# FFN residual: from VectorE's multiply-add to ScalarE's copy and an accumulating DMA

## The chip, the cores and the metric

One Trainium2 chip, 8 cores, each running the same program on its own data (two cores to a sequence). The metric is device time in microseconds of the slowest core.

## What is computed

A macaron layer on x of shape (4, 4096, 1024), float32:

```
x = x + 0.5 * ffn(layernorm(x))
x = x + attn(layernorm(x))
x = x + 0.5 * ffn(layernorm(x))

ffn(x):  h = bit_linear(x, w1)             # 1024 -> 4096; activations rounded to 8 bits per token,
                                           # weights to -1, 0, 1 times one scale
         h = depthwise_conv1d(h), 3 taps along the tokens, + bias
         h = silu(h)
         return bit_linear(h, w2)          # 4096 -> 1024
```

The last product of each FFN is rescaled per token (the activation scale times the weight scale times 0.5, the column `e2`), and x is added. That last step is what the change touches.

## The kernel before

The program has five stages, with a barrier between them: f1 (first FFN, on all 4096 tokens of a sequence), p2 (projections), p3 (attention), p4 (output projection), f2 (second FFN, on the core's own 2048 tokens). f1 and f2 are built by the same function `ffn`, with NG = 8 and NG = 4 groups of 512 tokens.

Each engine has an order of its own, written out as a loop over steps n, 32 steps to a group g, one per 128 hidden channels (c = n % 32). The engines meet only at semaphores. In step n:

- TensorE runs `up_proj(n)` (8 matmuls into `psM`, L653) and one `mm2_chunk` of the down-projection (8 matmuls into the four banks of `psA`, L627; L623 puts in a constant first when a pair of chunks opens a new output half). Up-projection n needs the H of step n - 2 (`hd`).
- VectorE does, in this order: the eviction (L490) if it is due; the first tap `t0` of channel n-2 (L500); H of channel n-1, out of PSUM (L521); the last tap `t2` of n-2 (L529); the running maximum M over channel n-3 (L564), which needs ScalarE's Abs; the requantisation multiply of a pair (L570) at offsets 4 to 19 of the group; and one stage of the LayerNorm of the next group (L383 statistics, L395 maximum).
- ScalarE does: Abs of channel n-3 (L807), the middle tap `t1` of n-1 (L817), the rounding of a pair (L826), SiLU of n-2 (L837), one LayerNorm stage (L715, L722).
- GpSimd keeps the convolution's halo: it copies two columns into H for channel n (L869, semaphore `cind`; t1 and the first tap wait for it) and saves two columns of H (L876, `coutd`; the H two steps on waits for it), and does the LayerNorm's power.
- SyncE issues all DMAs: token tiles for the LayerNorm (L312), the residual x (L320) and the stores (L327).

The down-projection of a group runs one group late. With offset o = n % 32 and A = 6, output columns 0 to 511 (h = 0) of group tg are complete at the end of offset 21 and are evicted at offset A + 16 = 22; columns 512 to 1023 (h = 1) are evicted at offset A = 6 one group later. An eviction is four instructions, one per 128 tokens, from the four banks of `psA` into four buffers `xres[k]` (they are a part of the tile `big`, so the trace calls them f1big and f2big). TensorE reuses bank k for the next half when `xod` says that it is read. For h = 0 and h = 1 the residual x is loaded into `xres[k]` beforehand by SyncE (at offset 10, and right after the stores of h = 0), and `xsv[k]` says that the store out of the buffer has landed.

The last group of an FFN has no LayerNorm of a next group beside it. After the last up-projection TensorE runs the remaining chunks alone.

Of the kernel before, what the change touches and what calls it, by code (L numbers as in the profile page):

```python
# [123 lines left out]
class Build:  # L124
# [75 lines left out]
    def ffn(self, ph, NG, NTOK, xsrc, xdst, startup):  # L200
# [98 lines left out]
        def tail(n):  # L299

            return n // 32 - 1, n % 32
# [3 lines left out]
        with nc.Block() as blk:  # L305
            @blk.sync
            def _(sync):
# [4 lines left out]
                    sync.dma_start(out=xin[:r, :], in_=xsrc[token0(i):token0(i) + r, :]  # L312
                                   ).then_inc(xild.h, xild.up(16))

                def load_res(g, h, k):
                    m = 8 * g + 4 * h + k
                    if m >= 4:
                        sync.wait_ge(xsv[k].h, xsv[k].at(16 * (m // 4)))
                    t = 512 * g + 128 * k
                    sync.dma_start(out=xres[k], in_=xsrc[t:t + 128, 512 * h:512 * (h + 1)]  # L320
                                   ).then_inc(xrl[k].h, xrl[k].up(16))

                def store_res(g, h):
                    for k in range(4):
                        t = 512 * g + 128 * k
                        sync.wait_ge(xod.h, xod.at(8 * g + 4 * h + k + 1))
                        sync.dma_start(out=xdst[t:t + 128, 512 * h:512 * (h + 1)],  # L327
                                       in_=xres[k]).then_inc(xsv[k].h, xsv[k].up(16))

# [20 lines left out]
                for n in range(LASTN):  # L350
                    g, ct = divmod(n, 32)
                    if n % 32 == 0 and g + 1 < NG:
                        load_x(4 * g + 5)
                    for i, s in ln_at(n):
                        if s == 6 and i < 4 * (g + 2):
                            load_x(i + 1)
                    tg, o = tail(n)
                    if o == 10 and 0 <= tg < NG:
                        if startup and tg == 0:
                            sync.wait_ge(ternd.h, ternd.at(2 * NC))  # L360
                        for k in range(4):
                            load_res(tg, 0, k)
                    if o == A + 17 and 0 <= tg < NG:
                        store_res(tg, 0)
                        for k in range(4):
                            load_res(tg, 1, k)
                    if o == A + 1 and 0 <= tg - 1 < NG:
                        store_res(tg - 1, 1)
                for s in xsv:
# [3 lines left out]
            def _(vector):  # L373
# [104 lines left out]
                for n in range(LASTN):  # L478
                    g, ct = divmod(n, 32)
                    tg, o = tail(n)  # L480
                    if startup and 34 <= n + 34 < 2 * NC:
                        tern_clip(n + 34)
                    for xg, h, at in ((tg, 0, A + 16), (tg - 1, 1, A)):
                        if o == at and 0 <= xg < NG:
                            vector.wait_ge(mm2d.h, mm2d.at(32 * xg + 16 * (h + 1)))
                            for k in range(4):
                                m = 8 * xg + 4 * h + k
                                vector.wait_ge(xrl[k].h, xrl[k].at(16 * (m // 4 + 1)))
                                c = 4 * (xg % 2) + k
                                vector.scalar_tensor_tensor(  # L490
                                    xres[k], psA[:, 512 * k:512 * (k + 1)],
                                    sm["e2"][:, c:c + 1], xres[k], AL.mult, AL.add
                                ).then_inc(xod.h, xod.up())
                    if 0 <= n - 2 < NS:
                        m = n - 2
                        c = m % 32
# [213 lines left out]
            def _(scalar):  # L710
# [82 lines left out]
                for n in range(LASTN):  # L793
                    tg, o = tail(n)
                    if startup and n + 34 < 2 * NC:
                        if n + 35 < 2 * NC:
                            tern_z(n + 35)
                        tern_out(n + 34)
                    if o == 4 and 0 <= tg < NG:
                        scalar.wait_ge(s2bd.h, s2bd.at(tg + 1))  # L800
                        if tg:
                            scalar.wait_ge(qtd.h, qtd.at(16 * tg))
                        scalar.copy(s2bc, psB[:, 0:512]).then_inc(s2cd.h, s2cd.up())
# [39 lines left out]
            def _(gpsimd):  # L843
# [13 lines left out]
                    gpsimd.wait_ge(ps_.h, ps_.n)  # L857
                for i in range(5):
                    rstd(i)
                for n in range(NS + 2):  # L860
                    for i, s in ln_at(n):
                        if s == 2:
                            rstd(i)
                    if 32 <= n < NS:
                        c = n % 32
                        gpsimd.wait_ge(t2d.h, t2d.at(n - 1))
                        gpsimd.wait_ge(t1d.h, t1d.at(n - 1))
                        gpsimd.wait_ge(coutd.h, coutd.at(n - 31))
                        gpsimd.tensor_copy(H[n % 2][:, 0:2], carry[:, 2 * c:2 * c + 2]  # L869
                                           ).then_inc(cind.h, cind.up())  # L870
                    if n < NS - 32:
                        c = n % 32
                        gpsimd.wait_ge(hd.h, hd.at(n + 1))
                        if n >= 32:
                            gpsimd.wait_ge(cind.h, cind.n)
                        gpsimd.tensor_copy(carry[:, 2 * c:2 * c + 2], H[n % 2][:, 512:514]  # L876
                                           ).then_inc(coutd.h, coutd.up())
# [669 lines left out]
```

## Time and profile before

| | |
|---|---|
| median of 3 runs | 3612.79 us (3396.15 to 3625.38) |
| profiled execution: span of its slowest core | 3396.8 us |
| the fastest run's own time | 3396.15 us |
| spans of the 8 cores | 3376.4 to 3396.8 us |
| TensorE, VectorE, ScalarE, GpSimd busy | 84%, 63%, 69%, 18% |
| DMA queues | 203.29 MB on SyncE's, none issued by GpSimd |

The profiled execution is one like the fastest run. Busy shares are means over five stages with different limits, so a stage has to be read by itself. An engine's idle time costs something only where it lies on the chain that sets the end.

### The profile page before, as it was taken

To read this page: it belongs to the slowest core of one execution; us is meant where nothing else is said; L and a number is where in the kernel's file an instruction comes from. 1 tells how busy PE (TensorE), PEld (TensorE's weight loads), DVE (VectorE), ACT (ScalarE), POOL (GpSimd) and SP (SyncE) were. 2 spreads that over 40 slices of the span, in tenths; PEclk is the share of its full clock that TensorE was granted. 3 is DMA by queue.
4 is the path that set the end of the run, shared out by engine and by line. 5 is a ranking of instruction groups with operands and counts; after the bars stand their busy time and mean duration, and the time that the engine had idled before them with its cause. 6 is when DMAs were issued, how large, how long until landed. Compare 5 with 4: busy or idle time off the path is not lost. (4 is left out here: it accounts for less than half of the span.)

```text
span 3396.8 us, 53088 instructions; the slowest of 8 cores (3376.4 to 3396.8 us)
## 1 busy us (share of the span) xinstructions
PE 2837.8 (84%) x14456; PEld 1168.1 (34%) x14456; DVE 2145.2 (63%) x3263; ACT 2330.9 (69%) x2770; POOL 611.8 (18%) x827
## 2 busy tenths in 40 slices
PE   0266999999997995899899999999999874699998
PEld 0044344344343442344322222222222233444443
DVE  4778998999996962223044444444444435999893
ACT  1788766766765642344499999999999804776672
POOL 0012543433443300001000000000000001344220
PEclk9988999999998997999899999999999987999999
DMA  5610111211210024432211211211211061111101
GB/s 176 225 42 13 57 44 38 69 45 38 69 44 32 26 65 145 155 109 89 68 24 24 47 24 24 47 24 24 47 24 24 16 233 39 38 44 38 57 26 62
DMA packets 81437, 206.68 MB, mean 61 GB/s; under 512 B 11385, under 2 KB 23801, under 8 KB 79100
## 3 DMA queue, kind: packets, MB, share of 16 engines
q1 hardware_dynamic: 81148, 203.29, 19.7%
q8 instruction: 125, 2.05, 0.3%
q14 instruction: 164, 1.34, 0.1%
HBM read 157.10 MB, written 46.14 MB: 60 GB/s over the span
## 5 line engine op out<-in xcount | busy, mean ns | idle before, releaser
L1369 ACT ACTIVATE p3et<-p3sc 128x1230 bf16<-128x1230 f32 (+3 forms) x720 | 801.8, 1187 | 57.3 <-PE p3av L1337 51.1
L1337 PE MATMUL p3av<-p3et,p3vx 128*128 128x410 bf16 (+1 forms) x2560 | 601.5, 341 | 0.4 <-ACT p3et L1369 0.4
L1318 PE MATMUL p3sc<-p3qd,p3kd 64*128 64x410 bf16 (+1 forms) x2560 | 433.2, 336 | 92.7 <-ACT p3et L1369 60.9
L627 PE MATMUL f1psA<-T,f1big 128*128 128x512 fp8e4 x2048 | 488.1, 380 | 8.6 <-ACT f1big L826 6.8
L1298 DVE TENSOR_TENSOR p3sc<-p3sc,p3strip 128x410 f32<-128x410 f32 (+17 forms) x432 | 201.9, 467 | 323.9 <-PE p3sc L1318 323.3
L817 ACT ACTIVATE f1cv<-f1H,cbsb,cwsb 128x512 f32<-128x512 f32 x256 | 207.8, 812 | 251.1 <-DVE f1H L521 243.6
L1276 DVE RECIPROCAL p3rr<-p3av 64x410 f32<-64x410 f32 (+1 forms) x80 | 217.5, 2719 | 223.7 <-PE p3av L1337 223.7
L876 POOL COPY f1small<-f1H 128x2 f32<-128x2 f32 x224 | 233.6, 1043 | 635.9 <-DVE f1H L521 433.6
L1337 PEld LDWEIGHTS p3av<-p3et,p3vx 128*128 128x128 bf16 x2560 | 179.5, 98 | 344.8 <-issue 284.1
L627 PEld LDWEIGHTS f1psA<-T,f1big 128*128 128x128 f16 x2048 | 191.5, 97 | 257.5 <-issue 45.6
L653 PE MATMUL f1psM<-f1big,T 128*128 128x512 bf16 x1024 | 242.7, 379 | 9.6 <-DVE f1H L521 9.3
L1318 PEld LDWEIGHTS p3sc<-p3qd,p3kd 64*128 64x128 bf16 x2560 | 108.9, 93 | 409.9 <-issue 409.9
L627 PE MATMUL f2psA<-T,f2big 128*128 128x512 fp8e4 x1024 | 244.6, 384 | 2.6 <-ACT f2big L826 1.9
L500 DVE SCALAR_TENSOR_TENSOR f1cv<-f1H,cwsb,f1cv 128x512 f32<-128x512 f32 x256 | 189.7, 741 | 1.7 <-ACT f1cv L817 1.1
L529 DVE SCALAR_TENSOR_TENSOR f1cv<-f1H,cwsb,f1cv 128x512 f32<-128x512 f32 x256 | 189.8, 741 | 0.1
L564 DVE TENSOR_TENSOR f1big<-f1big,f1cv 128x512 f32<-128x512 f32 x248 | 169.9, 685 | 31.0 <-ACT f1cv L807 30.6
L653 PE MATMUL f1psM<-f1uqT,T 128*128 128x512 bf16 x768 | 183.8, 381 | 6.4 <-DVE f1H L521 6.3
L1385 POOL COPY p3vx<-V 128x2048 bf16<-128x2048 bf16 x16 | 30.2, 1893 | 880.4 <-PE p3av L1337 880.3
L817 ACT ACTIVATE f2cv<-f2H,cbsb,cwsb 128x512 f32<-128x512 f32 x128 | 104.0, 812 | 122.8 <-DVE f2H L521 94.4
L1366 ACT ACTIVATE p3et<-p3sc,p3far 128x1227 bf16<-128x1227 f32 (+2 forms) x160 | 178.9, 1196 | 0.0
L807 ACT ACTIVATE f1cv<-f1big 128x512 f32<-128x512 f32 x256 | 159.9, 624 | 11.6
L837 ACT ACTIVATE f1big<-f1cv 128x512 f32<-128x512 f32 x256 | 157.2, 614 | 0.8 <-DVE f1cv L529 0.7
(163 smaller groups left out, 4068.4 us busy)
## 6 DMA issues: line engine op xcount, KB each, us to landing
f1big<-w SPq DMA_DIRECT2D x64, 512.0 KB, 5.8
f1big<-x SPq DMA_DIRECT2D x64, 256.0 KB, 4.5
x1s<-f1big SPq DMA_DIRECT2D x64, 256.0 KB, 2.6
p2in<-x1s SPq DMA_DIRECT2D x32, 512.0 KB, 4.4
p3kd<-kscr SPq DMA_DIRECT2D x32, 512.0 KB, 7.3
f1xin<-x SPq DMA_DIRECT2D x31, 512.0 KB
p3qd<-qscr SPq DMA_DIRECT2D x32, 256.1 KB, 8.0
kscr<-p2st SPq DMA_DIRECT2D x64, 128.0 KB, 2.1
```

What stands on the lines that cost most here:

```text
L500: vector.scalar_tensor_tensor(cv[m % 3][:, :], H[m % 2][:, 0:512], self.cw[:, 3 * c:3 * c + 1], cv[m % 3][:, :], AL.mult, AL.add).then_inc ...
L529: vector.scalar_tensor_tensor(cv[m % 3][:, :], H[m % 2][:, 2:514], self.cw[:, 3 * c + 2:3 * c + 3], cv[m % 3][:, :], AL.mult, AL.add).then ...
L627: ins = tensor.matmul(ps, yq[:, 512 * c + 128 * k:512 * c + 128 * (k + 1)], T2[:, 1024 * c + 512 * h:1024 * c + 512 * (h + 1)], start=Fals ...
L653: ins = tensor.matmul(psM[:, 512 * (n % 2):512 * (n % 2) + 512], lhs, uqT[g % 2][:, f, 2:514], start=(f == 0), stop=(f == ND - 1))
L817: scalar.activation(cv[m % 3][:, :], H[m % 2][:, 1:513], AF.Identity, bias=self.cb[:, c:c + 1], scale=self.cw[:, 3 * c + 1:3 * c + 2]).the ...
L876: gpsimd.tensor_copy(carry[:, 2 * c:2 * c + 2], H[n % 2][:, 512:514]).then_inc(coutd.h, coutd.up())
L1276: vector.reciprocal(r[num:num + 64, 0:qw], a[den:den + 64, 0:qw]).then_inc(rrd.h, rrd.up())
L1298: vector.tensor_tensor(sc[n % 2][:, a:qw], sc[n % 2][:, a:qw], strip[h % 2][:, q0 + a - rA:q0 + qw - rA], AL.add).then_inc(bandd.h, bandd. ...
L1318: ins = tensor.matmul(sc[n % 2][:, 512 * i:512 * i + qw], kd[s][p:p + 64, 128 * kt:128 * (kt + 1)], qd[s][p:p + 64, q0:q0 + qw], start=Tru ...
L1337: ins = tensor.matmul(av[b % 2][:, 0:qw], vx[h % 2][:, 128 * kt:128 * (kt + 1)], et[n % 3][:, QW * i:QW * i + qw], start=(t == 0 and i == ...
L1366: scalar.activation(dst[:, :, 0:qw], src[:, :, 0:qw], AF.Exp, bias=far[:, h:h + 1]).then_inc(expd.h, expd.up())
L1369: scalar.activation(dst[:, :, 0:qw], src[:, :, 0:qw], AF.Exp).then_inc(expd.h, expd.up())
```

## The change

The residual is no longer loaded by SyncE and added by VectorE. ScalarE copies each bank with the column scale into `xres[k]`; a DMA issued by GpSimd adds x from HBM into that buffer (`accum_op=AL.add`); SyncE stores the buffer when that DMA has landed. ScalarE now waits until the store before it out of the same buffer has landed. GpSimd's loop runs to the last step, and its four issues stand ahead of its halo copies of the same step.

```diff
@@ sync
-                def load_res(g, h, k):
-                    m = 8 * g + 4 * h + k
-                    if m >= 4:
-                        sync.wait_ge(xsv[k].h, xsv[k].at(16 * (m // 4)))
-                    t = 512 * g + 128 * k
-                    sync.dma_start(out=xres[k], in_=xsrc[t:t + 128, 512 * h:512 * (h + 1)]
-                                   ).then_inc(xrl[k].h, xrl[k].up(16))
                 def store_res(g, h):
                     for k in range(4):
                         t = 512 * g + 128 * k
-                        sync.wait_ge(xod.h, xod.at(8 * g + 4 * h + k + 1))
+                        sync.wait_ge(xrl[k].h, xrl[k].at(16 * (2 * g + h + 1)))
                         sync.dma_start(out=xdst[t:t + 128, 512 * h:512 * (h + 1)],
                                        in_=xres[k]).then_inc(xsv[k].h, xsv[k].up(16))
@@ sync, step loop
-                    if o == 10 and 0 <= tg < NG:
-                        if startup and tg == 0:
-                            sync.wait_ge(ternd.h, ternd.at(2 * NC))
-                        for k in range(4):
-                            load_res(tg, 0, k)
                     if o == A + 17 and 0 <= tg < NG:
                         store_res(tg, 0)
-                        for k in range(4):
-                            load_res(tg, 1, k)
@@ vector, step loop, ahead of the taps
-                    for xg, h, at in ((tg, 0, A + 16), (tg - 1, 1, A)):
-                        if o == at and 0 <= xg < NG:
-                            vector.wait_ge(mm2d.h, mm2d.at(32 * xg + 16 * (h + 1)))
-                            for k in range(4):
-                                m = 8 * xg + 4 * h + k
-                                vector.wait_ge(xrl[k].h, xrl[k].at(16 * (m // 4 + 1)))
-                                c = 4 * (xg % 2) + k
-                                vector.scalar_tensor_tensor(
-                                    xres[k], psA[:, 512 * k:512 * (k + 1)],
-                                    sm["e2"][:, c:c + 1], xres[k], AL.mult, AL.add
-                                ).then_inc(xod.h, xod.up())
@@ scalar, step loop, ahead of Abs, t1, rounding and SiLU
+                    for xg, h, at in ((tg, 0, A + 16), (tg - 1, 1, A)):
+                        if o == at and 0 <= xg < NG:
+                            scalar.wait_ge(mm2d.h, mm2d.at(32 * xg + 16 * (h + 1)))
+                            if startup and xg == 0 and h == 0:
+                                scalar.wait_ge(ternd.h, ternd.at(2 * NC))
+                            for k in range(4):
+                                c = 4 * (xg % 2) + k
+                                if 2 * xg + h:
+                                    scalar.wait_ge(xsv[k].h, xsv[k].at(16 * (2 * xg + h)))
+                                scalar.activation(xres[k], psA[:, 512 * k:512 * (k + 1)],
+                                                  AF.Identity, scale=sm["e2"][:, c:c + 1]
+                                                  ).then_inc(xod.h, xod.up())
@@ gpsimd
-                for n in range(NS + 2):
+                def add_res(g, h):
+                    for k in range(4):
+                        t = 512 * g + 128 * k
+                        gpsimd.wait_ge(xod.h, xod.at(8 * g + 4 * h + k + 1))
+                        gpsimd.dma_start(out=xres[k], in_=xsrc[t:t + 128,
+                                                               512 * h:512 * (h + 1)],
+                                         accum_op=AL.add).then_inc(xrl[k].h, xrl[k].up(16))
+
+                for n in range(LASTN):
+                    tg, o = tail(n)
+                    for xg, h, at in ((tg, 0, A + 16), (tg - 1, 1, A)):
+                        if o == at and 0 <= xg < NG:
+                            add_res(xg, h)
                     for i, s in ln_at(n):
```

## Rows read from the trace of the kernel before

**Rows 1.** The page: span, and busy time of each engine.
```profile
span 3396.8 us, 53088 instructions; the slowest of 8 cores (3376.4 to 3396.8 us)
PE 2837.8 (84%) x14456; PEld 1168.1 (34%) x14456; DVE 2145.2 (63%) x3263; ACT 2330.9 (69%) x2770; POOL 611.8 (18%) x827
```
**Rows 2.** Windows of one f1 group: span, busy us (instructions) per engine, clock, DMA.
```profile
408.00:469.00 61.00, 61.00 (x292) 27.79 (x290) 53.21 (x91) 35.95 (x56) 18.73 (x36) 1.00 0.14 45
469.00:537.00 68.00, 59.70 (x283) 25.39 (x283) 65.90 (x100) 52.84 (x75) 36.81 (x36) 1.00 0.18 55
```
**Rows 3.** The chain that ended last, in order of time: start, us, what.
```profile
3089.47 2.06 DVE f2big L490 x3
```
**Rows 4.** Groups by line and shape: count, busy us, mean ns, idle before.
```profile
L490 DVE SCALAR_TENSOR_TENSOR f1big<-f1psA,f1small,f1big 128x512 f32<-128x512 f32 x64 | 43.5, 742 | 42.0 <-PE f1psA L627 41.9
...
L826 ACT ACTIVATE f1big<-f1big 128x1024 f16<-128x1024 f32 x128 | 133.5, 1043 | 5.8 <-DVE f1big L570 4.7
...
L756 ACT ACTIVATE f1big<-f1big,r1rec 128x1024 f32<-128x1024 f32 x32 | 36.2, 1137 | 0.0
...
L1133 ACT CAST p2st<-p2psK 128x512 bf16<-128x512 f32 x64 | 37.0, 583 | 34.3 <-PE p2psK L1099 34.3
```
**Rows 5.** Timeline at an h = 0 eviction: start, us, engine, line, operation.
```profile
408.86 2.73 DVE L490 SCALAR_TENSOR_TENSOR f1big<-f1psA,f1small,f1big 128x512 f32<-128x512 f32 x4 [0.62 <-PE f1psA L627]
...
410.00 0.39 PE L623 MATMUL f1psA<-cs,negsb 2*128 2x512 f16 x1
...
413.04 1.11 POOL L876 COPY f1small<-f1H 128x2 f32<-128x2 f32 x1 [7.13 <-DVE f1H L521]
...
413.32 1.90 PE L653 MATMUL f1psM<-f1big,T 128*128 128x512 bf16 x8
...
420.24 1.90 PE L653 MATMUL f1psM<-f1big,T 128*128 128x512 bf16 x8
```
**Rows 6.** Timeline at an h = 1 eviction with LayerNorm beside it.
```profile
597.49 1.13 ACT L722 ACTIVATE f1q<-f1xin,f1small 128x1024 f16<-128x1024 f32 x1
597.54 2.71 DVE L490 SCALAR_TENSOR_TENSOR f1big<-f1psA,f1small,f1big 128x512 f32<-128x512 f32 x4
598.53 0.61 ACT L807 ACTIVATE f1cv<-f1big 128x512 f32<-128x512 f32 x1
...
601.71 2.25 POOL L876 COPY f1small<-f1H 128x2 f32<-128x2 f32 x1 [5.30 <-DVE f1H L521]
...
602.09 0.68 DVE L564 TENSOR_TENSOR f1big<-f1big,f1cv 128x512 f32<-128x512 f32 x1
...
608.69 0.73 DVE L500 SCALAR_TENSOR_TENSOR f1cv<-f1H,cwsb,f1cv 128x512 f32<-128x512 f32 x1
...
610.60 0.68 DVE L564 TENSOR_TENSOR f1big<-f1big,f1cv 128x512 f32<-128x512 f32 x1
```
**Rows 7.** Timeline at an h = 1 eviction without LayerNorm.
```profile
1129.72 2.73 DVE L490 SCALAR_TENSOR_TENSOR f1big<-f1psA,f1small,f1big 128x512 f32<-128x512 f32 x4 [0.17 <-PE f1psA L627]
...
1134.28 0.68 DVE L564 TENSOR_TENSOR f1big<-f1big,f1cv 128x512 f32<-128x512 f32 x1
```
**Rows 8.** Timeline at the load of the last token tile (127 rows).
```profile
1043.25 0.25 SPq L312 DMA_DIRECT2D f1xin<-x  x1
...
1065.67 1.29 DVE L383 BATCH_NORM_STATS2 f1small<-f1xin 127x6 f32<-127x512 f32 x2 [17.47 <-DMA f1xin<-x]
...
1077.53 0.69 DVE L521 TENSOR_TENSOR f1H<-f1psM,f1e1bc 128x512 f32<-128x512 f32 x1 [2.15 <-PE f1psM L653]
```
**Rows 9.** Timeline at the end of f1.
```profile
1298.49 2.73 DVE L490 SCALAR_TENSOR_TENSOR f1big<-f1psA,f1small,f1big 128x512 f32<-128x512 f32 x4 [27.72 <-PE f1psA L627]
1299.32 2.29 SPq L327 DMA_DIRECT2D x1s<-f1big  x4
```
**Rows 10.** DMA issues: count, KB each, median us from issue to landing.
```profile
f1big<-x SPq DMA_DIRECT2D x64, 256.0 KB, 4.5
x1s<-f1big SPq DMA_DIRECT2D x64, 256.0 KB, 2.6
```

## The prediction, made before the changed kernel ran

> **What bounds the kernel now.** I read five views, in this order. The page says where the span goes: five stages, of which only the two FFNs hold the changed code, in f1 from about 345 us on and in f2, which ends the span. TensorE is busy 84% of the span and VectorE 63%, but that is an average over stages [rows 1]. The windows cut one FFN group of 32 steps in two. Between 408 and 469 us TensorE has no gap at all (61.0 us of 61) and VectorE is busy 53.2; between 469 and 537 VectorE is busy 65.9 of 68 and TensorE 59.7 [rows 2]. So a group has a half that TensorE bounds, just after the eviction of the first 512 output columns (h = 0, step offset 22), and a half that VectorE bounds, from the requantisation at offset 4 on, in which the eviction of the second 512 columns (h = 1, offset 6) lies. The chain that ended last agrees: in f2 it runs over an h = 1 eviction on VectorE, at 3089.47 [rows 3].
>
> Counting evictions by place: there are 8 x 2 in f1 and 4 x 2 in f2, 24 of four instructions. h = 1 in the VectorE-bound half: 8 times, six of them beside a LayerNorm of the next group, two (the next-to-last group of each FFN has none to do) without. h = 0 in the TensorE-bound half: 10 times, one of them beside a stall (below). The other six lie after the last up-projection, where VectorE has nothing else; two of those end their FFN.
>
> **Removed from VectorE.** 96 scalar_tensor_tensor of 742 ns, four in 2.73 us [rows 4, 5]. The most this can give is what lies on the path: 8 x 2.73 = 21.8 us.
>
> **Added to ScalarE.** 96 ACTIVATE Identity out of PSUM, 128x512, with a scale column. No such row exists. The cast of 128x512 out of PSUM took 583 ns. A scale column costs 90 ns: 1137 ns with one against 1043 for the same 128x1024 without [rows 4]. So 0.67 us each; successive ones overlap a little as elsewhere on ScalarE, about 2.55 us for four. Bounds 2.2 and 2.9.
>
> What is queued behind matters more than the length. ScalarE has to wait for the same matmuls as VectorE did, and the block stands ahead of Abs(n-3), which VectorE's max of the same step needs, and of t1(n-1), the first tap of the convolution.
> h = 1 with LayerNorm, on the event at 597.54 [rows 6]: ScalarE is in the 1.13 us normalisation from 597.49, so it copies from 598.6 to 601.15, then runs Abs (598.53 before) until 601.75. VectorE, freed of its 2.73 us, does its two taps and H by 599.5 and then waits for that Abs: its max starts at 601.8 and not at 602.09. Gain 0.3 us of 2.7: the eviction has changed engine but not left the chain.
> h = 1 without LayerNorm, at 1129.72 [rows 7]: ScalarE is free, copies until 1132.25, Abs until 1132.9; the max that started at 1134.28 starts at 1132.9. Gain 1.35 us, twice, 2.7 in all.
> h = 0, at 408.86 [rows 5]: TensorE goes on with the next up-projection, comes back to the first of these banks at 410.00 and works through the four until 413.32, 0.83 us each, slower than either engine frees them; so the next up-projection starts at 413.32 as before. Gain nothing, nine times; what hides the edit is TensorE's own pace (413.32 to 420.24 is two steps of 3.46 us).
>
> **The one stall.** The last token tile of f1 has 127 rows, and its load keeps VectorE idle for 17.5 us, and with it the eviction that TensorE waits for [rows 8]. ScalarE does not stand behind that load, so it evicts during the stall, and TensorE spends it on the next chunk. VectorE's H of two steps later, at 1077.53 before, could start near 1072.8, 4.7 us earlier, if GpSimd lets it.
>
> **Added to GpSimd.** 96 DMA issues, four before its work of the step. This is the unknown. GpSimd then copies the two halo columns (L869) that t1 and the first tap wait for. Call the time of one issue d. The trace has no DMA issued by GpSimd. Nearest rows: SyncE issues four stores in 2.29 us, 0.57 each, the lower bound [rows 9]; GpSimd's own halo saves of 256 numbers take 1.11 us and, at other places, 2.25, the upper one [rows 5, 6]. I take d = 1.5, near the middle (1.4), a little up because an accumulating transfer needs more described than a copy. What it may cost before anyone waits:
> h = 1: GpSimd finishes the halo save about 601.15 (H ends 598.9, the copy takes 2.25), issues until 601.15 + 4d, then 0.5 halo and 0.81 for t1(6). The tap that follows started at 608.69, so 4d may be 6.2; by the other way round, t1, requantisation, SiLU, Abs (3.3 us) before the max at 610.60 [rows 6], 5.65. At d = 1.5 that costs 0.35 us, six times, and eats the 0.3 gained: +2 us. At d = 0.57 it is -2 us, at 2.25 it is 3.35 x 6 = +20 us. Without LayerNorm: -2.7 us at 1.5, +4 at 2.25.
> h = 0: H(21) now ends at 409.6, the save (1.11 us) at 410.7, then 4d and 2.75 us for halo, t1, tap and H(23), which the up-projection at 420.24 needs [rows 5]. So 4d may be 6.7. Free at 1.5; at 2.25 it is 2.4 x 9 = +22 us.
> The stall: at 1.5 the H comes back to 1077.2, gain 0.3; at 0.57 gain 4; at 2.25 a loss of 2.7.
>
> **SyncE.** Its 96 loads of the residual go (L320), it now waits in front of each store for the accumulation. Behind it in its queue are token loads, the next one 6 or more steps (over 20 us) later, so nothing waits. The stores still land long before their buffer is wanted 16 steps on. The bytes moved from HBM are the same.
>
> **Ends of the two FFNs.** Nothing covers the last eviction. Before: copies from 1298.49, the last store issued about 1301.0, landed 2.6 us later, near 1303.6 [rows 9, 10]. After: ScalarE is done at 1301.0, GpSimd begins its last issue at 1299.3 + 3d = 1303.8, the accumulation lands as the residual load did, 4.5 us from its issue [rows 10], 1308.3, and then the store's 2.6: 1310.9. That is 7.3 us later, twice, +14.6 us (d = 0.57: +9.2; d = 2.25: +19).
> The price of landing I take from a row; the Trainium skill (DMA: Bandwidth & Descriptors, Anatomy of one DMA) fits a DMA begun by GpSimd with 2.0 us and bytes over 436 GB/s. For 256 KB that is an estimate of 2.6 us, and the term would be 3.8 us smaller. The trace's 4.5 us for the same bytes, issued four at a time, speaks for the larger value.
>
> **Sum** at d = 1.5: +14.6 (ends) + 2 (h = 1) - 2.7 (h = 1, no LayerNorm) - 0.3 (stall) = +13.6, say +14 us. At d = 0.57 it is 9.2 - 2 - 2.7 - 4 = 0; at d = 2.25, 19 + 20 + 4 + 22 + 3 = +68.
> The profiled execution spans 3396.8 us and the fastest run took 3396.2, so nothing lies around the span; the median of the three runs, 3612.8, is of executions 6% longer. I add the difference to the median: 3627 us, 0.4% over it.
>
> **Rivals.**
> *GpSimd's issue is long (slower).* Place: the halo copy behind four issues. It decides from 4d = 5.65 at h = 1 and 6.7 at h = 0; over both, each further us costs 6 + 2 + 10 + 2, about 20 us. At 2.25 us it is +68 (3681), at 2.5 about +88 (3701). For: GpSimd's same copy stretches from 1.11 to 2.25 us by what else goes on [rows 5, 6], and the issue writes its lists through the same engine. Against: SyncE's 0.57.
> The Trainium skill (SBUF — State Buffer, in the box on DVE blocking DMA) states that a DMA from GpSimd stands still while VectorE is in a mode that takes the shared port pair, and that an operation of two SBUF inputs contends only with GpSimd's reads. The stretched copies can be read by the second, as the 2.25 us one runs beside such operations. The first kind is rare behind an eviction, tiny columns of about 0.2 us, so by this rule nothing is added.
> *The accumulation lands late.* The far row is the 127-row load, 22 us from issue to landing (1043.3 to 1065.6) against 4.5 [rows 8, 10]: 2 x 17.5 more at the two ends, +49 in all (3662). The inner evictions have over 50 us to spare. To be slower by 2% it must take about 33 us.
> *VectorE's time comes back whole (faster).* If Abs did not stand behind the copies: -21.8 - 4.7 + 9.2 = -17 us (3596). Against: the order written for ScalarE. Even all 24 evictions, 65 us, would be under 2%.
>
> **Chances.** Forecast, d up to about 1.7 and landing of a few us: 0.60. d from 1.7 to 2.2: 0.14. d over 2.25: 0.15. Late landing: 0.07, of it 0.02 beyond 2%. VectorE whole: 0.04. A measurement of this kernel tells about 2% from no change. The range runs from -15 to +65 us, 3598 to 3678; it takes in all but the last part of the slow case. Faster by over 2% 0.03 (only by something not seen here), within 0.80, slower 0.17.
>
> **What would show it.** In the changed kernel: VectorE's busy time falls by 71 us and ScalarE's rises by some 64; at the h = 1 evictions VectorE now waits for ScalarE's L807 by 2 us and the step is as long as before; the time per group stays at about 129 us (the two windows of rows 2); the span from the last matmul of f1 to the first load of the next stage grows by 7 us; GpSimd's issues are 1 to 2 us. I am wrong if ScalarE waits for L869 by more than 2 us behind each eviction (d too small), or if VectorE does not wait for Abs (gain not eaten).

## The result, and the profile after

The changed kernel took 3409.63 us (median of 22 runs), the kernel before 3400.24 us (median of 22 runs on the same chips). The ratio of the two is 1.0022 [1.0013, 1.0030], so the changed kernel is 0.2% slower, about 7.5 us. The interval leaves out 1, but the difference is far inside the 2% that was called no difference. The forecast was 3627 us with a range of 3598 to 3678, so the measured time lies below the whole range. Two of the three runs shown ahead of the prediction were executions some 6% longer, as is the changed kernel's run of 3616.6 us, in which cores 4 to 7 show a granted clock of about 0.86 where the others have 0.96, and the ratios leave such executions out. The prediction had added its +14 us to a median that was one of them.

The page of the changed kernel, on the slowest of its cores (core 1), answers to [rows 1]:

```profile
span 3402.2 us, 53088 instructions; the slowest of 8 cores (3382.9 to 3402.2 us)
...
PE 2834.2 (83%) x14456; PEld 1172.3 (34%) x14456; DVE 2084.8 (61%) x3167; ACT 2384.4 (70%) x2866; POOL 650.4 (19%) x923
```

VectorE lost 60.4 us of busy time, ScalarE gained 53.5 and GpSimd 38.6, and the slowest core's span grew by 5.4. To see where, I took marks from the timeline of every core and averaged over the eight. "Inside" is the time from the start of an FFN's first eviction instruction to the start of its last one, whichever engine does them; the "end" that follows is counted from that same start.

| mean of 8 cores, us | before | after | difference |
|---|---|---|---|
| up to the first f1 eviction | 405.3 | 405.5 | +0.2 |
| inside f1 | 891.3 | 884.5 | -6.8 |
| start of f1's last eviction instruction to the first load of p2 | 10.6 | 18.6 | +8.0 |
| p2 to p4, until the first LayerNorm statistics of f2 | 1479.5 | 1476.7 | -2.8 |
| to the first f2 eviction | 235.1 | 236.0 | +0.9 |
| inside f2 | 358.9 | 356.7 | -2.2 |
| start of f2's last eviction instruction to the end | 6.4 | 15.5 | +9.1 |
| span | 3387.1 | 3393.5 | +6.4 |

So the change earns 9.0 us inside the two FFNs and loses 17.1 at their ends. The stages between, which it does not touch, moved by 1 to 3 us from kernel to kernel in all the runs below (1475.6 to 1479.5 for p2 to p4); that -2.8 is not the change's.

The windows that answer to [rows 2] (columns as there): VectorE has fewer instructions, TensorE nearly the same busy time.

```profile
408.00:469.00 61.00, 60.91 (x291) 27.77 (x290) 50.65 (x87) 38.33 (x61) 19.89 (x40) 1.00 0.19 45
469.00:537.00 68.00, 60.42 (x289) 25.97 (x287) 64.32 (x98) 55.62 (x80) 34.92 (x40) 1.00 0.21 55
```

The groups by line and shape, for the two new kinds of instruction (count, busy us, mean ns, idle before and what ended it):

```profile
L850 POOL DMA_DIRECT2D f1big<-x x64 | 57.7, 1152 | 101.7 <-ACT f1big L782 70.3 <-issue 22.9 <-DVE f1cv L503 8.1
...
L782 ACT ACTIVATE f1big<-f1psA,f1small 128x512 f32<-128x512 f32 x64 | 38.7, 685 | 47.6 <-PE f1psA L601 47.6
```

The copy took 685 ns (forecast 0.67 us), four of them 2.40 to 2.43 us. A DMA issue took 1.15 us of GpSimd (forecast 1.5); the records of successive issues overlap, and three take 2.75 us together. But there are 22.9 us of "issue" idle time in front of the issues of f1 as well, and the timeline shows what that is. It is the h = 1 eviction that [rows 6] shows for the kernel before, here on core 1:

```profile
598.52 2.40 ACT L782 ACTIVATE f1big<-f1psA,f1small 128x512 f32<-128x512 f32 x4
...
599.80 2.75 POOL L850 DMA_DIRECT2D f1big<-x  x3 [0.23 <-ACT f1big L782]
...
600.80 0.63 ACT L793 ACTIVATE f1cv<-f1big 128x512 f32<-128x512 f32 x1
...
601.61 0.69 DVE L538 TENSOR_TENSOR f1big<-f1big,f1cv 128x512 f32<-128x512 f32 x1 [2.09 <-ACT f1cv L793]
...
604.75 0.87 POOL L850 DMA_DIRECT2D f1big<-x  x1 [2.21 <-issue]
...
606.15 0.82 ACT L803 ACTIVATE f1cv<-f1H,cbsb,cwsb 128x512 f32<-128x512 f32 x1 [1.11 <-POOL f1H L867]
...
608.21 0.73 DVE L474 SCALAR_TENSOR_TENSOR f1cv<-f1H,cwsb,f1cv 128x512 f32<-128x512 f32 x1
```

Two things are to be read here. VectorE does its two taps and H without the eviction, and then waits 2.09 us for the Abs that stands behind the copies, so its max starts at 601.61 and not at 602.09. And GpSimd issues three DMAs in 2.75 us, stands 2.21 us with nothing to wait for in the program, and issues the fourth: the four keep it from 599.80 to 605.62, 5.8 us, and the halo copy (L867, at 605.29) and the middle tap (L803) come behind them. Over all 192 blocks of the eight cores the pause ahead of the fourth issue is 1.3 to 4.8 us (median 1.5) and the block 4.9 to 8.4 (median 5.1). What sets it stands in the same trace: the fourth issue begins 0.25 to 0.36 us after the first of the four DMAs has landed, in every one of the 192. Where the first lands late, as here (4.6 us after its issue; 3.8 at the end of f1), the pause is long.

At the h = 0 eviction ahead of this one the middle tap waits longer for the halo copy than it does here:

```profile
545.01 0.82 ACT L803 ACTIVATE f1cv<-f1H,cbsb,cwsb 128x512 f32<-128x512 f32 x1 [2.43 <-POOL f1H L867]
```

The DMA issues of the page (count, KB each, median us from issue to landing) answer to [rows 10]. The accumulation took 5.6 us where the plain load took 4.5, and the store 3.7 where it took 2.6:

```profile
f1big<-x POOLq DMA_DIRECT2D x64, 256.0 KB, 5.6
x1s<-f1big SPq DMA_DIRECT2D x64, 256.0 KB, 3.7
```

The end of f1 on core 1, which answers to [rows 9], and then the end of f2:

```profile
1292.81 2.43 ACT L782 ACTIVATE f1big<-f1psA,f1small 128x512 f32<-128x512 f32 x4 [27.93 <-PE f1psA L601]
1294.10 2.67 POOL L850 DMA_DIRECT2D f1big<-x  x3 [24.34 <-ACT f1big L782]
1298.01 6.24 SPq L319 DMA_DIRECT2D x1s<-f1big  x4
1298.30 0.86 POOL L850 DMA_DIRECT2D f1big<-x  x1 [1.53 <-issue]
1312.68 0.32 SPq L949 DMA_DIRECT2D p2in<-x1s  x1
...
3384.59 2.43 ACT L782 ACTIVATE f2big<-f2psA,f2small 128x512 f32<-128x512 f32 x4 [27.93 <-PE f2psA L601]
...
3389.71 7.28 SPq L319 DMA_DIRECT2D out<-f2big  x4
3390.01 0.88 POOL L850 DMA_DIRECT2D f2big<-x2s  x1 [1.49 <-issue]
```

In f1 GpSimd's last issue ends at 1299.16, 3.9 us after the last copy (1295.24), and SyncE's last store, which waits for that accumulation, is issued by 1304.25; in f2 the two are at 3390.89 and 3396.99. The next stage's first load comes 8.4 us after that last store is issued, and it came 8.5 us after it on the same core of the kernel before: the whole delay is passed on, and nothing covers any of it.

The stall at the load of the 127-row tile, which answers to [rows 8]:

```profile
1049.06 2.43 ACT L782 ACTIVATE f1big<-f1psA,f1small 128x512 f32<-128x512 f32 x4 [0.93 <-PE f1psA L601]
...
1064.98 1.29 DVE L368 BATCH_NORM_STATS2 f1small<-f1xin 127x6 f32<-127x512 f32 x2 [17.36 <-DMA f1xin<-x]
...
1073.42 0.86 POOL L850 DMA_DIRECT2D f1big<-x  x1 [1.90 <-issue]
...
1074.62 0.82 ACT L803 ACTIVATE f1cv<-f1H,cbsb,cwsb 128x512 f32<-128x512 f32 x1 [4.84 <-POOL f1H L867]
...
1075.61 0.75 DVE L474 SCALAR_TENSOR_TENSOR f1cv<-f1H,cwsb,f1cv 128x512 f32<-128x512 f32 x1 [4.24 <-ACT f1cv L803]
...
1076.28 0.68 DVE L495 TENSOR_TENSOR f1H<-f1psM,f1e1bc 128x512 f32<-128x512 f32 x1
```

ScalarE evicts while VectorE is caught behind the load, as foreseen; then GpSimd's four issues hold back the halo copy, the middle tap waits 4.84 us for it and the first tap 4.24 us for the middle tap. What that is worth is worked out below, over all cores. The list of waits over f1 shows it by engine and line: first the row of the kernel before (core 5), then the ones of after (core 1), each with us in total, times, and the longest.

```profile
PE f1psA L623 <- DVE f1big L490: 16.5, 1, 16.5
DVE f1big L564 <- ACT f1cv L807: 13.3, 20, 1.6
```

```profile
ACT f1cv L803 <- POOL f1H L867: 37.1, 25, 4.8
...
DVE f1big L538 <- ACT f1cv L793: 32.0, 32, 2.1
...
PE f1psA L597 <- ACT f1big L782: 1.0, 1, 1.0
```

TensorE's wait of 16.5 us for an eviction is gone, and VectorE waits 18.7 us longer for Abs.

### The profile page after: what moved, and what is told of

Its sections match the earlier page's. It is cut to its first block and busy times, and to the rows that moved or that the text cites. A ratio compares the mean times of both kernels' runs of the same rounds, so it can differ in the third digit from the quotient of the medians.

```text
span 3402.2 us, 53088 instructions; the slowest of 8 cores (3382.9 to 3402.2 us)
## 1 busy us (share of the span) xinstructions
PE 2834.2 (83%) x14456; PEld 1172.3 (34%) x14456; DVE 2084.8 (61%) x3167; ACT 2384.4 (70%) x2866; POOL 650.4 (19%) x923
## 5 line engine op out<-in xcount | busy, mean ns | idle before, releaser
L803 ACT ACTIVATE f1cv<-f1H,cbsb,cwsb 128x512 f32<-128x512 f32 x256 | 208.4, 814 | 211.3 <-DVE f1H L495 172.9
L874 POOL COPY f1small<-f1H 128x2 f32<-128x2 f32 x224 | 202.3, 903 | 598.9 <-DVE f1H L495 395.0
L803 ACT ACTIVATE f2cv<-f2H,cbsb,cwsb 128x512 f32<-128x512 f32 x128 | 104.3, 815 | 111.0 <-DVE f2H L495 69.3
```

Of the source, the lines that this page charges most:

```text
L803: scalar.activation(cv[m % 3][:, :], H[m % 2][:, 1:513], AF.Identity, bias=self.cb[:, c:c + 1], scale=self.cw[:, 3 * c + 1:3 * c + 2]).the ...
```

## The experiments

All ratios are to the kernel before, measured on the same chip beside it. "Inside" and "end" are the marks of the table above, means of the 8 cores of one profiled execution. The diffs show the lines that matter; the rest of an edit is named where something is left out.

**The ends done the old way.** The last eviction of each FFN goes back to VectorE with a load of x ahead of it (SyncE's load, and its store that waits for VectorE, are left out of the diff); the other evictions stay as changed.

```diff
+                    if o == A and tg - 1 == NG - 1:          # VectorE
+                        vector.wait_ge(mm2d.h, mm2d.at(32 * NG))
+                        for k in range(4):
+                            vector.wait_ge(xl[k].h, xl[k].at(16))
+                            ...scalar_tensor_tensor(xres[k], psA..., e2, xres[k], mult, add)
-                        if o == at and 0 <= xg < NG:         # ScalarE and GpSimd
+                        if o == at and 0 <= xg < NG and (xg, h) != (NG - 1, 1):
```

> The changed kernel, except that the last eviction of each FFN (2 of 24) is done as before: residual loaded by SyncE, added by VectorE out of PSUM, stored. Theory (the loss is the uncovered chain copy, issue, accumulation, store): both ends shrink from about 18.6 and 15.5 us back to 10.6 and 6.4, so 17 us less than the changed kernel, about 9 us less than before, ratio 0.997. Rival (the ends are longer because the barrier behind a software DMA is): they stay, ratio 1.002.

Measured: 3388.19 us, ratio 0.9958 [0.9933, 0.9984]. The two ends went back from 18.6 and 15.5 us to 10.5 and 6.7, the insides stayed (884.4 and 357.1). So 16.9 of the 17.1 us belong to the two uncovered chains copy, issue, landing, store, and the rival, a longer barrier behind such DMAs, is out. With the chains taken away, the moved evictions make the kernel about 0.4% faster than before.

**The copies behind Abs.** In ScalarE's step the block of copies stands after Abs(n-3) (and after the small copy of offset 4 that stands there too).

```diff
@@ scalar
-                    <the four copies>
                     if 0 <= n - 3 < NS:
                         ...
                         scalar.activation(cv[m % 3][:, :], yslot(m), AF.Abs ...)
+                    <the four copies>
```

> The changed kernel with ScalarE's four copies moved one operation down, behind Abs of the same step. Theory (VectorE's 2.1 us wait for Abs eats the gain of h = 1): the wait goes, and the 8 evictions of the VectorE-bound half give 1 to 2 us each, 8 to 14 us in all, ratio 0.998 to 1.000. Rival (GpSimd's issues hold the halo copy, so t1 starts no earlier): the wait turns into one on t1, at most 2 us in all, ratio 1.002.

Measured: 3408.55 us, ratio 1.0010 [0.9978, 1.0042]; inside 885.0 and 358.2, so nothing was gained where 8 to 14 us were expected. The clearest look at why is the same order with a larger room for GpSimd's descriptors (below), which takes GpSimd's pause away.

```diff
-                            dynamic_dma_scratch_size=1024)
+                            dynamic_dma_scratch_size=1216)
```

> Both edits together: ScalarE's copies behind Abs, and 1216 bytes for GpSimd's descriptors. Abs first alone moved nothing (f1 885, f2 358), the larger ring alone gave 880.9 and 355.5. Theory (Abs first paid nothing because GpSimd's late halo took the place of that wait): with GpSimd 2.2 us shorter it pays now, about 1 us at each of 8 evictions, f1 876 and f2 353, ratio 0.997. Rival (VectorE has slack behind the eviction in any case): as the ring alone, 0.999.

Measured: 3400.12 us, ratio 1.0012 [0.9979, 1.0044]; inside 881.0 and 355.5. Its timeline at the same h = 1 eviction, core 1 (here L781 is Abs and L792 the copy):

```profile
598.43 0.62 ACT L781 ACTIVATE f1cv<-f1big 128x512 f32<-128x512 f32 x1
...
598.95 2.39 ACT L792 ACTIVATE f1big<-f1psA,f1small 128x512 f32<-128x512 f32 x4
...
599.36 0.68 DVE L538 TENSOR_TENSOR f1big<-f1big,f1cv 128x512 f32<-128x512 f32 x1
...
601.16 3.65 POOL L850 DMA_DIRECT2D f1big<-x  x4
601.23 0.82 ACT L803 ACTIVATE f1cv<-f1H,cbsb,cwsb 128x512 f32<-128x512 f32 x1
...
602.22 0.75 DVE L474 SCALAR_TENSOR_TENSOR f1cv<-f1H,cwsb,f1cv 128x512 f32<-128x512 f32 x1 [1.05 <-ACT f1cv L803]
...
604.31 0.64 ACT L781 ACTIVATE f1cv<-f1big 128x512 f32<-128x512 f32 x1
...
605.12 0.69 DVE L538 TENSOR_TENSOR f1big<-f1big,f1cv 128x512 f32<-128x512 f32 x1 [0.88 <-ACT f1cv L781]
```

The max no longer waits (599.36), but the next tap waits 1.05 us for the middle tap that is now behind the copies, and the next max 0.88 us for the next Abs: 1.93 us in two pieces in place of 2.09 in one. ScalarE runs without a gap from the normalisation at 597.39 to this Abs. The window over these two steps (columns as in [rows 2]) has ScalarE busy all of 7.51 us and VectorE 5.79 of them:

```profile
597.39:604.90 7.51, 6.93 (x36) 2.69 (x34) 5.79 (x10) 7.51 (x12) 5.93 (x6) 1.00 0.53 110
```

Beside a LayerNorm ScalarE has no room in these steps, so 2.4 us more on it come out late wherever they stand. At the two evictions without a LayerNorm Abs ahead does gain 0.7 us each; f1 shows nothing of it, as its first full group took 1.5 us longer in this kernel (124.6 against 123.0), for a reason that was not followed up.

**GpSimd's issues behind both halo copies of the step.** The loop's `add_res` stands after the copies of L867 and L874.

```diff
@@ gpsimd
-                    for xg, h, at in ((tg, 0, A + 16), (tg - 1, 1, A)):
-                        if o == at and 0 <= xg < NG:
-                            add_res(xg, h)
                     for i, s in ln_at(n):
                     ...
                         gpsimd.tensor_copy(carry[...], H[n % 2][:, 512:514]).then_inc(coutd.h, ...)
+                    for xg, h, at in ((tg, 0, A + 16), (tg - 1, 1, A)):
+                        if o == at and 0 <= xg < NG:
+                            add_res(xg, h)
```

> The changed kernel with GpSimd's four issues moved behind its two halo copies of the same step. Theory (the issues cost only where the halo is late: behind the stall and at the evictions without LayerNorm): t1's 51 us of waits for L867 fall to below 15, and the time by 4 to 7 us, ratio 1.000 to 1.001; the ends stay. Rival (long issues cost at every eviction): over 15 us less, ratio below 0.998.

Measured: 3417.49 us, ratio 1.0044 [1.0018, 1.0070]; inside f1 894.3, ten more than the changed kernel, inside f2 358.8. This went against both expectations. Its timeline at the h = 1 eviction, core 1 (L864 fetches the halo, L871 saves it):

```profile
593.78 2.39 ACT L782 ACTIVATE f1big<-f1psA,f1small 128x512 f32<-128x512 f32 x4
...
600.14 2.25 POOL L871 COPY f1small<-f1H 128x2 f32<-128x2 f32 x1 [4.92 <-DVE f1H L495]
...
602.33 2.74 POOL L850 DMA_DIRECT2D f1big<-x  x3
...
606.49 0.87 POOL L850 DMA_DIRECT2D f1big<-x  x1 [1.42 <-issue]
...
607.69 0.81 ACT L803 ACTIVATE f1cv<-f1H,cbsb,cwsb 128x512 f32<-128x512 f32 x1 [4.52 <-POOL f1H L864]
...
608.68 0.75 DVE L474 SCALAR_TENSOR_TENSOR f1cv<-f1H,cwsb,f1cv 128x512 f32<-128x512 f32 x1 [1.37 <-ACT f1cv L803]
```

The last halo save of the step waits for that step's H, so the block now begins 8.5 us behind the start of the copies and not 1.3, and holds back the halo fetch of the step after: the middle tap waits 4.52 us for it. Beside a LayerNorm each h = 1 eviction became 1.3 us longer than in the changed kernel, 7.7 of the ten. "Behind the urgent work" of an in-order engine can mean "ahead of the next urgent work".

**Room for more descriptors.** Only the line `dynamic_dma_scratch_size` of above, 1024 to 1216 bytes, on the changed kernel.

> The changed kernel with 1216 instead of 1024 bytes per partition for the descriptors of GpSimd's DMAs. GpSimd pauses 1.5 to 2.2 us before each fourth issue. Theory (the fourth has no room until the first has been worked off): the pause goes, an eviction takes GpSimd 3.6 us and not 5.8; each end is 1.5 us shorter, behind the stall 2 us; 4 to 6 us in all, ratio 1.001. Rival (the pause is a limit of three software DMAs in flight, or the fourth semaphore): pause and time stay, 1.002.

Measured: 3399.51 us, ratio 0.9988 [0.9962, 1.0015]; inside 880.9 and 355.5, that is 3.6 and 1.2 us less than the changed kernel. The pause is gone, so it is neither a limit of three such DMAs in flight nor the fourth semaphore; it is the room. The ends gave back 0.7 and 0.6 us and not 1.5 each, as the accumulations now took 6.4 us to land. The group of GpSimd's issues has no "issue" idle time any more (it had 22.9 us):

```profile
L850 POOL DMA_DIRECT2D f1big<-x x64 | 58.1, 1392 | 74.9 <-ACT f1big L782 74.6
```

**One issue per step.** After the halo fetch, in each of four steps, GpSimd issues one of the four DMAs; the room stays at 1024 bytes.

```diff
-                    for xg, h, at in (...):                   # ahead of the halo fetch
-                        if o == at and 0 <= xg < NG:
-                            add_res(xg, h)
+                    for xg, h, at in (...):                   # behind the halo fetch
+                        if 0 <= xg < NG and 0 <= o - at < 4 and (xg, h) != (NG - 1, 1):
+                            add_res(xg, h, [o - at])
+                    if n == NS + 32 + A:                      # the last eviction: all four
+                        add_res(NG - 1, 1)
```

> The changed kernel with GpSimd's four issues spread over four steps, one each, between the two halo copies; only the last eviction of each FFN issues all four at once. Four behind both copies were 10 us worse than four ahead. Theory (a block of 5.8 us in a row makes the next halo late wherever it stands, one issue of 0.9 us does not): f1 881 or less, f2 355.5, no pause inside, ratio 0.999. Rival (it is the place behind the halo copies that costs): f1 890 or more, ratio 1.004.

Measured: 3401.83 us, ratio 1.0008 [0.9996, 1.0019]; inside 881.0 and 355.5. The same as with the larger room. These two agree on what the block of 5.1 us costs inside, against 3.65 us or against single issues: 4.7 to 4.8 us in all.

**No residual at all.** GpSimd issues nothing and the store waits for ScalarE's copy only. This kernel leaves x out of both FFN outputs.

```diff
-                        sync.wait_ge(xrl[k].h, xrl[k].at(16 * (2 * g + h + 1)))
+                        sync.wait_ge(xod.h, xod.at(8 * g + 4 * h + k + 1))
-                        if o == at and 0 <= xg < NG:
+                        if False:
                             add_res(xg, h)
```

> The changed kernel without its 96 accumulating DMAs: x isn't added in the two FFNs, ScalarE copies and SyncE stores at once. It shows what the move from VectorE to ScalarE is worth by itself. Theory (GpSimd's issues take back a part inside the FFNs, and the accumulation all of the ends): ends 10.5 and 6.6 us, evictions of f1 from first to last 877 to 879 us (891 before, 884.5 in the changed kernel), f2 354; ratio 0.995. Rival (the issues cost nothing inside): 884 and 357, ratio 0.997.

Measured: ratio 0.9981 [0.9953, 1.0009], an interval too wide to tell the two expectations apart, so the marks have to do it: mean span 3373.5 us against 3387.1; inside 881.0 and 355.5, ends 10.2 and 6.7. The insides lie between the two expectations. Once GpSimd's block is short or spread, then, issuing the 96 DMAs and moving their bytes cost nothing inside the FFNs, and moving the eviction alone from VectorE to ScalarE is worth 10.3 us in f1 and 3.4 in f2.

**The load of the 127-row tile in two parts**, on the kernel before: rows 0 to 111 and 112 to 126.

```diff
+                    if r == 127:
+                        sync.dma_start(out=xin[:112, :], in_=xsrc[token0(i):token0(i) + 112, :]
+                                       ).then_inc(xild.h, xild.up(16))
+                        sync.dma_start(out=xin[112:r, :], in_=xsrc[token0(i) + 112:token0(i) + r, :]
+                                       ).then_inc(xild.h, xild.up(16))
+                        return
@@ VectorE, ahead of the statistics
-                        vector.wait_ge(xild.h, xild.at(16 * (i + 1)))
+                        vector.wait_ge(xild.h, xild.at(16 * (i + 1 + (r == 127))))
```

> The kernel before, with the load of the last token tile (127 rows) as two DMAs of 112 and 15 rows. Theory (127 rows go through one DMA engine, and the stall of 17.4 us is that load): the load takes about 5 us, VectorE's wait goes, f1 is 15 to 17 us shorter, ratio 0.995 to 0.996. Rival (another chain takes the place of the wait): under 5 us.

Measured: ratio 0.9934 [0.9914, 0.9953]; mean span 3364.5 us against 3387.1; inside f1 870.8 against 891.3, 20.5 us less, more than the 15 to 17 expected. The group of 32 steps that held the stall took 127.9 us, as its neighbours do, and not 148.1. In its timeline (core 1) the statistics start 4.5 us after the second issue, and without a wait:

```profile
1041.06 0.33 SPq L313 DMA_DIRECT2D f1xin<-x  x1
...
1041.43 0.45 SPq L315 DMA_DIRECT2D f1xin<-x  x1
...
1045.93 1.28 DVE L389 BATCH_NORM_STATS2 f1small<-f1xin 127x6 f32<-127x512 f32 x2
```

The 22 us of the one load [rows 8] are a matter of its shape: the same rows in two DMAs were there within 4.9 us of the first issue. The Trainium skill (DMA: Bandwidth & Descriptors, How many engines (k)) states that a tile of 127 partitions is put on a single DMA engine, and that the count used is the largest up to 16 that divides the partitions, which gives 16 for 112 and 15 for 15. The fall from 22 us to under 4.9 agrees with that.

**The change on top of that split.** The same edit on the changed kernel.

> The changed kernel with the last token tile loaded in two DMAs. Theory (4 of the 7 us that the change gains inside f1 come from the eviction that ScalarE does during the stall): f1 falls by 10 to 14 us only, against 20.5 in the kernel before, to 871 to 874; the ends stay; ratio 0.998. Rival (the gain has nothing to do with the stall): f1 falls by 20 to 864.

Measured: 3391.47 us, ratio 0.9963 [0.9942, 0.9984]; inside f1 867.5, which is 17.0 less than the changed kernel (10 to 14 expected, 20 by the rival) and 3.3 less than the kernel before with the split (870.8). Without the stall the change thus earns 3.3 us in f1; with it, 6.8. The stall is worth 3.5 us to it.

**Less room, 512 bytes**, on the changed kernel: the rival of the long issue, made to happen.

> The changed kernel with 512 instead of 1024 bytes for the descriptors of GpSimd's DMAs. Theory (room for one accumulation at a time): GpSimd pauses ahead of the second, third and fourth issue, about 3.5 to 4.5 us each, and an eviction takes it 14 to 17 us, not 5.8. By the forecast's slope of 20 us for each us more, 8 to 11 us more cost 160 to 220 us, ratio 1.05 to 1.065; the ends grow by 9 us each. Rival (the steps behind have slack): under 50 us, 1.015.

Measured: 3571.82 us, ratio 1.0488 [1.0435, 1.0542]; inside 990.9 and 399.5, ends 25.5 and 22.2. At an h = 1 eviction on core 1 GpSimd now pauses in front of every issue but the first:

```profile
622.05 0.94 POOL L850 DMA_DIRECT2D f1big<-x  x1 [0.27 <-ACT f1big L782]
...
626.82 0.90 POOL L850 DMA_DIRECT2D f1big<-x  x1 [3.83 <-issue]
...
635.46 0.87 POOL L850 DMA_DIRECT2D f1big<-x  x1 [3.21 <-issue]
...
636.67 0.81 ACT L803 ACTIVATE f1cv<-f1H,cbsb,cwsb 128x512 f32<-128x512 f32 x1 [9.43 <-POOL f1H L867]
```

The block lasts 14.3 us here (median of all 13.9) and not 5.8, and each issue begins 0.3 us after the one before it has landed. The forecast's rule (each us beyond 5.65 at the 8 h = 1 places and beyond 6.7 at the 10 of h = 0 delays the step) gives 8 x 8.65 + 10 x 7.6 = 145 us inside; the insides grew by 106.4 + 42.8 = 149.2, and the ends by another 13.6 (9 each expected). By place (the table in the next section) it was 7.6 us at h = 1 and 8.8 at h = 0, so a part of the agreement is two deviations that cancel. The rival's mechanism is real and its slope about right; at 1024 bytes its condition is not met.

**The best of all put together**: one issue per step, the last evictions on VectorE, the tile load in two parts.

> The changed kernel with three edits: GpSimd's issues one a step, the last eviction of each FFN as before (SyncE loads, VectorE adds), the last token tile loaded in two DMAs. If the terms add up: f1 881 less the stall (about 14 us here, since 4 of before's were regained already) 867, f2 355.5, ends 10.5 and 6.7; 28 us less than before, 5 less than before with the split tile alone; ratio 0.992. Rival (they overlap): no better than 0.9934.

Measured: 3369.05 us, ratio 0.9895 [0.9854, 0.9935], 1.0% below the kernel before, itself within the 2% called no difference; inside 866.4 and 356.1, ends 10.6 and 6.7, mean span 3357.6 against 3364.5 for the kernel before with the split alone. So most of this gain is the split, and the moved evictions are worth 6.6 us inside (4.4 and 2.2) when neither an end nor GpSimd's block pays for them.

## Why the prediction was wrong, point by point

**The step that failed is the anchor.** "I add the difference to the median: 3627 us". Two of its three values were over 6% above the third, and the same text had found that the profiled execution, 3396.8 us, is one like the fastest run. With 22 runs the median of the kernel before is 3400.2, so all of the range stood some 200 us too high; no mechanism in the sum reaches that far. Added to the profiled execution, the sum would have given 3411 us, against 3409.6. That closeness is partly luck: the sum was +14 us and the measured difference about half of it.

**The sum of +14 us (measured +6.4 on the mean span, +7.5 by the ratio) had terms off both ways.** The terms inside can be measured by place: the time of twelve steps around an eviction, from H(n-3) to H(n+9), n being the step of the eviction. The first table has it as the mean over all places of a kind and 8 cores, the second has the terms.

| twelve steps around, us | before | changed | one issue a step | 512 bytes |
|---|---|---|---|---|
| h = 1 beside a LayerNorm (6) | 52.85 | 52.56 | 52.19 | 60.02 |
| h = 1 without (2) | 48.51 | 47.28 | 47.04 | 55.25 |
| h = 0 (9) | 41.80 | 41.80 | 41.73 | 50.54 |
| h = 0 at the stall (1) | 62.5 | 59.0 | 57.9 | 68.1 |

| term | forecast, us | measured, us | from |
|---|---|---|---|
| h = 1 beside a LayerNorm | +2 | -1.8 | 6 x (52.56 - 52.85) |
| h = 1 without | -2.7 | -2.5 | 2 x (47.28 - 48.51) |
| h = 0 | 0 | 0.0 | the third row |
| the stall | -0.3 | -3.5 | the fourth row; also -6.8 with the stall, -3.3 without |
| elsewhere inside | none | -1.2 | what is left of the -9.0 |
| ends | +14.6 | +17.1 | last evictions on VectorE take it back |
| sum | +13.6 | +8.1 | the rest, -1.7, is scatter of the other stages |

*Issue time on GpSimd.* The forecast took d = 1.5 us, 6.0 for four. Measured were 1.15 us of busy time, ends 0.9 us apart, and a median of 5.1 us for four (5.8 at the eviction shown), of which 1.5 is a pause ahead of the fourth. So the length of the block was near the forecast for a reason that was not in it, which is luck. The decision points 5.65 and 6.7 lie above most blocks, and the block did cost little: against one issue a step, 0.4 us at each h = 1 eviction beside a LayerNorm, next to nothing at h = 0, and 1.1 at the stall.

*h = 1 beside a LayerNorm.* The picture on ScalarE and VectorE was right to 0.4 us in each row: copies 598.52 to 600.92 (forecast 598.6 to 601.15), the max at 601.61 (601.8). The gain was then forecast to be lost again behind GpSimd, and it was not: the first tap came at 608.21, 0.48 before that of [rows 6]. The step that missed is GpSimd's halo save, which was to last until 601.15: with H 2.7 us earlier it took 0.51 us and not 2.25, so the block could begin at 599.80, and it ended at 605.62 where 607.15 was forecast. The reason given for the small gain, Abs behind the copies, was half right. VectorE does wait 2.09 us there, but with Abs ahead of the copies the twelve steps take as long (52.12 us against 52.19 at equal room for GpSimd). What binds in these two steps is ScalarE, busy without a gap.

*The stall.* Forecast 0.3 us, with 4.7 if GpSimd lets it, read at the H two steps behind. At that H the forecast was near: counted from the end of the load, it came 0.8 us earlier than before (10.4 against 11.2, means of 8 cores), and 4.2 us earlier with one issue a step (7.0). But the steps behind it made the lost time up: at the twelfth H the changed kernel is 3.5 us ahead of the kernel before, and one issue a step would add only 1.0. The forecast took one instruction for the whole effect.

*Ends.* +8.0 and +9.1 against 7.3 each. (The forecast's lower bound, +9.2 at d = 0.57, is +9.0 by its own terms.) The last issue came 4.2 us after the first (forecast 4.5), but accumulations took 5.6 us to land in the median and stores 3.7, where the rows of before gave 4.5 and 2.6. The estimate of 2.6 us by the Trainium skill's fit (DMA: Bandwidth & Descriptors, Anatomy of one DMA) was further off than the row.

*The rivals.* A long issue: its condition not met, its slope shown by the kernel with 512 bytes. A late landing: 1 us and not 17. VectorE's time back whole: no, at most 13.7 us of 26.5 came back even with nothing on GpSimd.

*Signs named ahead.* VectorE's busy time fell by 60 and not 71 us, and ScalarE's rose by 54 and not 64. The forecast had multiplied single instructions that overlap (96 x 742 ns); by blocks it is 24 x 2.73 = 65.5 and 24 x 2.40 = 57.6 us, and where the few us that are left went was not followed up. GpSimd's 96 issues are 86 us, but its busy time rose by 39 only, as its halo saves in f1 fell from 233.6 to 202.3 us among others. The ordinary group became 0.5 us shorter (128.3 to 127.8). And one sign of being wrong did come about: "ScalarE waits for L869 by more than 2 us behind each eviction". On the 8 cores it did so behind 61 of the 80 h = 0 evictions and 39 of the 64 of h = 1 that have an up-projection beside them; with one issue a step it did behind none. The sign was meant to show that d had been put too small, and it had not been. The wait is there and costs little, as the table by place shows: at h = 0 the steps are no longer than before. A wait on an engine that has time to spare is not a cost.

What stays open: 1.2 us of the gain inside that lie at none of the places above, and why Abs ahead of the copies lengthened f1's first full group.

## What to carry to other kernels

Look at the single runs before adding a difference to their median: where the profiled execution agrees with the fastest of them, it is the anchor. Moving work off one engine gave back here only what the receiving engine had spare in those same steps, and beside a LayerNorm the order on it made no difference; and a chain of copy, issue, landing and store costs its whole length where nothing covers it, so treat the last round by itself. DMAs issued by an in-order engine in a block hold back its next small task; one per step, just behind the urgent work, cost nothing inside the FFNs here. And judge a delay several steps behind the place where it arises: here most of it had gone by then.

## What the runs showed of the hardware that was not expected

With 1024 bytes of room for GpSimd's descriptors three DMAs of 128 x 512 float32 are issued with their ends 0.9 us apart, and the fourth begins only when the first has landed, 0.25 to 0.36 us after it in each of 192 cases (a pause of 1.3 to 4.8 us, median 1.5). With 1216 bytes all four go in 3.65 us. With 512 bytes each but the first begins 0.3 us after the one before it has landed (pauses of 3.0 to 5.3 us, median 3.3), and the kernel is 4.9% slower.

The landing of such an accumulation depends on how many are under way. The DMA rows of the pages say so (median us from issue to landing last): first the kernel with 1216 bytes, then the one with one issue per step. The changed kernel with 1024 bytes had 5.6 and the one with 512 bytes 4.3.

```profile
f1big<-x POOLq DMA_DIRECT2D x64, 256.0 KB, 6.4
```

```profile
f1big<-x POOLq DMA_DIRECT2D x64, 256.0 KB, 3.9
```

And a load of 127 rows took 22 us where the same rows as 112 and 15 were there within 4.9: a tile shortened by one row is worth a look at its load.
